# Attention and feed-forward block, one sequence per core: steps in pairs, scores up to four steps ahead, w2 not centred

**Profiler page.** The page is one execution under the profiler, slowest core; times in us unless marked ns, Lnnn a source line. Parts: engine busy times, 40 slices in busy tenths (PEclk is TensorE's granted clock), DMA queues, the critical chain, the costliest instruction groups (busy, mean ns, idle before and its releaser), DMA issues.

```text
span 56.4 us, 1240 instructions; the slowest of 8 cores (55.8 to 56.4 us)
## 1 busy us (share of the span) xinstructions
PE 48.5 (86%) x400; PEld 39.7 (70%) x400; DVE 40.5 (72%) x163; ACT 35.0 (62%) x115; POOL 30.7 (54%) x47
## 2 busy tenths in 40 slices
PE   0999989979999999999959936999998999699900
PEld 0988968638696868888737716877875879589900
DVE  0023757875999979689999999979978875663520
ACT  4400348998999785959295669594939790808000
POOL 5924303519998494969488449998095100303030
PEclk9999999999999999999999999999999999999999
DMA  0576999992000000000000000000000000000101
GB/s 0 105 108 130 261 328 319 330 342 81 0 0 0 17 0 0 6 0 0 0 0 0 0 0 0 12 0 0 0 0 0 0 12 0 0 0 0 47 0 47
DMA packets 1573, 3.02 MB, mean 54 GB/s; under 512 B 160, under 2 KB 1056, under 8 KB 1568
## 3 DMA queue, kind: packets, MB, share of 16 engines
q1 hardware_dynamic: 1568, 2.96, 18.3%
HBM read 2.83 MB, written 0.13 MB: 52 GB/s over the span
## 4 chain that ended last, share of the span: by engine, by line
PE 43%; DVE 21%; DMA 11%; issue 8%; POOL 8%; SPq 2%; ACT 1%; POOLq 1%; DVEq 0%
DMA w_sb<-w_qkv 11%; PE bank L761 8%; PE bank L779 7%; DVE probs L491 6%; PE bank L814 6%; POOL probs L293 6%; PE bank L793 5%; PE bank L733 3%; PE bank L743 2%; PE bank L734 2%; PE bank L735 2%; DVE qk_lo L482 2%; PE bank L744 2%; PE bank L745 2%; PE bank L849 2%
## 5 line engine op out<-in xcount | busy, mean ns | idle before, releaser
L379 ACT ACTIVATE probs<-probs,neg_max 128x256 f32<-128x256 f32 (+1 forms) x32 | 14.4, 451 | 6.5 <-DVE neg_max L491 6.5
L293 POOL TENSOR_TENSOR probs<-probs,inv_total 128x512 f32<-128x512 f32 (+1 forms) x15 | 12.6, 846 | 7.2 <-DVE inv_total L498 7.2
L491 DVE CUSTOM_DVE_ANT_0 probs<-bank,mask 128x256 f32<-128x256 f32 (+1 forms) x32 | 9.8, 351 | 2.1 <-PE bank L761 1.8
L779 PE MATMUL bank<-ident,probs 128*128 128x128 f32 x48 | 8.0, 287 | 1.5 <-POOL probs L293 1.4
L779 PEld LDWEIGHTS bank<-ident,probs 128*128 128x128 f32 x48 | 5.1, 141 | 3.8 <-POOL probs L293 2.4
L793 PE MATMUL bank<-probsT,v_sb 128*64 128x128 f32 x96 | 7.5, 283 | 0.0
L863 PE MATMUL bank<-ident 128*128 128x128 f32 x24 | 5.7, 414 | 1.5 <-POOL ident L261 1.4
L863 PEld LDWEIGHTS bank<-ident 128*128 128x128 f32 x24 | 5.1, 316 | 1.8 <-POOL ident L261 1.4
L351 ACT ACTIVATE w_hi<-w_sb 128x128 fp32r<-128x128 f32 (+2 forms) x8 | 2.9, 410 | 5.6 <-DMA w_sb<-w_qkv 5.6
L391 ACT COPY probsT<-bank 128x256 f32<-128x256 f32 x18 | 5.7, 371 | 0.7 <-PE bank L779 0.4
L379 ACT ACTIVATION_READ_ACCUMULATOR probs<-probs,neg_max 128x1 f32 x32 | 6.1, 190 | 0.0
(11 more groups left out here) (104 smaller groups left out, 106.1 us busy)
## 6 DMA issues: line engine op xcount, KB each, us to landing
w_sb<-w_qkv SPq DMA_DIRECT2D x1, 768.0 KB, 8.4
wo_sb<-w_out SPq DMA_DIRECT2D x1, 512.0 KB, 9.8
wf_sb<-w_ffn SPq DMA_DIRECT2D x1, 512.0 KB, 10.6
w_sb<-w_qkv SPq DMA_DIRECT2D x2, 192.0 KB, 5.3
w_sb<-w_qkv SPq DMA_DIRECT2D x1, 384.0 KB, 6.9
x_sb<-x SPq DMA_DIRECT2D x1, 128.0 KB, 3.1
out<-y SPq DMA_DIRECT2D x2, 64.0 KB, 1.6
col_sb<-columns SPq DMA_DIRECT2D x1, 71.0 KB, 9.5
```

Of the source, the lines that this page charges most:

```text
L293: nc.gpsimd.tensor_tensor(p_, p_, inv_total[:, s].unsqueeze(2).to_broadcast([P, 2, keys(s)]), ALU.mult).then_inc(probs_ready, 1)
L379: nc.scalar.activation(p_, p_, ACT.Exp, bias=neg_max[:, s, h:h + 1], scale=-1.0, accum_out=total[:, s, h:h + 1]).then_inc(exp_done, 1)
L491: nc.vector.tensor_tensor_reduce(out=probs[:, s, h, 0:k], in0=ps_score[s][h][:, 0:k], in1=mask[:, 2 * P - k:], scale=1.0, scalar=MASKED, o ...
L779: last = nc.tensor.transpose(ps_T[s][:, o:o + P], probs[:, s, h, kt * P:(kt + 1) * P], ident[:])
```

**Starting point.**

| what | value |
|---|---|
| median of 3 executions | 58.31 us (57.91 to 58.38) |
| the profiled execution: its own time | 58.44 us |
| its span | 56.4 us (cores 55.8 to 56.4) |
| busy TensorE, VectorE | 47.9 us (85%), 40.4 us (72%) |
| busy ScalarE, GpSimd | 35.0 us (62%), 30.7 us (54%) |
| chain of waits, by engine | PE 43%, DVE 21%, DMA 11%, issue 8%, POOL 8% |
| granted TensorE clock | 1.0 of full speed on all cores |

**Computes.**

```python
x = x + attn(layernorm(x), w_qkv, w_out)      # causal, softmax(q k^T / sqrt(64)) v, then w_out
h = layer_norm(layernorm(x), ln1_g, ln1_b)
h = einsum('bsd,hd->bsh', h, ternary_quant(w1)) + b1   # ternary: -s, 0 or s, s = mean |w|
h = gelu(h, approximate=False)
h = layer_norm(h, ln2_g, ln2_b)               # over the 512 hidden values
x = x + einsum('bsh,dh->bsd', h, ternary_quant(w2)) + b2
```

**Patch.** The calls of every engine are written out one by one in a new order; the loops over steps are gone. In the first tile, too, two steps are made and masked together, each pair of scores in one bank; in the second tile scores are made up to four steps ahead. The probabilities of steps 12 and 13 are copied by VectorE, not ScalarE. The sums of absolute weights go from VectorE to ScalarE. The gain factors are formed late, just ahead of the first affine_h. w2 is no longer centred: TensorE forms the sums over w2 by eight matmuls with the factors broadcast along the free axis, and the mean times the row of gains is subtracted from the result of down instead.

```diff
...
+    LATE = (STEPS - 4, STEPS - 3)
...
     def tile_of(s):
...
     def key_tiles(steps):
...
-        return sum(keys(s) for s in range(steps)) // P
+        return sum(keys(s) for s in range(steps) if s not in LATE) // P
...
-        ps_score = [(bank[4], bank[6]) if s > PAIRS and s % 2 else (bank[0], bank[1]) for s in range(STEPS)]
+        def score_bank(s, h):
+            if s < PAIRS:
+                return bank[h][:, s % 2 * S:][:, 0:S]
+            return bank[h if s // 2 % 2 else (4, 6)[h]][:, s % 2 * P:][:, 0:P]
+        ps_score = [[score_bank(s, h) for h in range(2)] for s in range(STEPS)]
...
         def in_pair(s):
...
-        ps_T = [bank[2 + s % 2] if s < PAIRS else bank[{STEPS - 2: 0, STEPS - 1: 1}.get(s, 2)] for s in range(STEPS)]
+        ps_T = [bank[2 + s % 2] if s < PAIRS else bank[{STEPS - 2: 6, STEPS - 1: 4}.get(s, 2)] for s in range(STEPS)]
...
-        ps_out = [bank[{STEPS - 2: 6, STEPS - 1: 4}.get(s, 5)][:, (P if PAIRS - 2 <= s < STEPS - 2 and s % 2 else 0):][:, 0:P]
+        ps_out = [bank[{STEPS - 2: 0, STEPS - 1: 1}.get(s, 5)][:, (P if s < STEPS - 2 and s % 2 else 0):][:, 0:P]
...
+            def weight_sum(n):
+                act.wait_ge(ffn_loaded, 16)
+                nc.scalar.activation(absolute[:, n], wf_sb[:, n], ACT.Abs, accum_out=abs_sum[:, n:n + 1]).then_inc(abs_done, 1)
             def gelu(f):
...
             def mask_and_max(s):
...
-                dve.wait_ge(scores_made, s + 1)
+                dve.wait_ge(scores_made, s + 1 if s < 2 else s + 2 - s % 2)
...
-                    nc.vector.tensor_tensor_reduce(out=probs[:, s, h, 0:k], in0=ps_score[s][h][:, 0:k],
+                    nc.vector.tensor_tensor_reduce(out=probs[:, s, h, 0:k], in0=ps_score[s][h],
...
+            def late_probsT_copy():
+                dve.wait_ge(probsT_made, STEPS - 2)
+                both = bank[2][:].rearrange("p (s c) -> p s c", s=2)
+                nc.vector.tensor_copy(probsT[:, STEPS - 4:STEPS - 2, 0:2 * P], both).then_inc(late_probsT_ready, 1)
             def out_copy(s):
...
-            def weight_sum(n):
-                dve.wait_ge(ffn_loaded, 16)
-                nc.vector.tensor_reduce(abs_sum[:, n:n + 1], wf_sb[:, n], mybir.AxisListType.X, ALU.add,
-                                        apply_absolute_value=True).then_inc(abs_done, 1)
             def weight_means():
...
+            def weight_gains():
+                dve.wait_ge(inv_scale_ready, 1)
...
-            def add_shift(c):
-                chunk, factor = tern[:, 1, c * P:(c + 1) * P], gc2[:, 1, c:c + 1]
-                into = w2_sum[:, 1] if c == HC - 1 else shift_sum[:, c]
-                if c == 0:
-                    nc.vector.tensor_scalar(into, chunk, factor, None, ALU.mult).then_inc(shift_summed, 1)
-                else:
-                    dve.wait_ge(shift_summed, c)
-                    nc.vector.scalar_tensor_tensor(out=into, in0=chunk, scalar=factor, in1=shift_sum[:, c - 1],
-                                                   op0=ALU.mult, op1=ALU.add).then_inc(shift_summed, 1)
-            def centre_w2():
+            def w2_rows():
...
-                nc.vector.scalar_tensor_tensor(out=w2_centred[:],
-                                               in0=ps_w2[:, 0:E].unsqueeze(1).to_broadcast([P, HC, E]),
-                                               scalar=-1.0 / HID, in1=w2_gain[:], op0=ALU.mult,
-                                               op1=ALU.add).then_inc(w2_ready, 1)
-            def sum_bias():
-                dve.wait_ge(w2_summed, 1)
-                nc.vector.tensor_tensor(bias_row[:], ps_w2[:, E:2 * E], b2_row, ALU.add).then_inc(bias_ready, 1)
+                nc.vector.tensor_copy(gain_row[:], ps_w2[:, 0:E])
+                nc.vector.tensor_tensor(bias_row[:], ps_w2[:, E:2 * E], b2_row, ALU.add).then_inc(rows_ready, 1)
...
             def ln2(f):
...
-                if f == 0:
-                    dve.wait_ge(w2_summed, 1)
...
             def residual(f):
-                dve.wait_ge(bias_ready, 1)
+                dve.wait_ge(rows_ready, 1)
...
             def ln3(f):
...
+                nc.vector.tensor_scalar(neg_mean[:, f:f + 1], sums, -1.0 / HID, None, ALU.mult).then_inc(mean_ready, 1)
+            def subtract_mean(f):
+                dve.wait_ge(mean_ready, f + 1)
+                dve.wait_ge(down_made, HC * (f + 1))
+                nc.vector.scalar_tensor_tensor(out=centred[:, f], in0=gain_row[:], scalar=neg_mean[:, f:f + 1],
+                                               in1=ps_down[f], op0=ALU.mult, op1=ALU.add).then_inc(centred_ready, 1)
...
             def output(f):
...
-                dve.wait_ge(down_made, HC * (f + 1))
-                nc.vector.scalar_tensor_tensor(out=y[:, f], in0=ps_down[f], scalar=r3[:, f:f + 1],
+                dve.wait_ge(centred_ready, f + 1)
+                nc.vector.scalar_tensor_tensor(out=y[:, f], in0=centred[:, f], scalar=r3[:, f:f + 1],
...
             def scores(s):
...
-                if s >= 1:
-                    pe.wait_ge(scores_masked, 2 * s if s <= PAIRS else 2 * s - 2)
+                if 1 <= s < PAIRS:
+                    pe.wait_ge(scores_masked, 2 * (s if s == 1 else s - s % 2))
+                elif s >= PAIRS + 2:
+                    pe.wait_ge(scores_masked, 2 * max(PAIRS, s - s % 2 - 2))
...
-                        last = nc.tensor.matmul(ps_score[s][h][:, 0:k], a[d], c[d], start=n == 0, stop=n == len(terms) - 1)
+                        last = nc.tensor.matmul(ps_score[s][h], a[d], c[d], start=n == 0, stop=n == len(terms) - 1)
...
             def transpose_probs(s):
...
-                if s >= STEPS - 2:
-                    pe.wait_ge(scores_masked, 2 * STEPS - 2)
-                elif s >= 2:
+                if 2 <= s < STEPS - 2:
...
             def weigh_values(s):
...
-                if s >= STEPS - 2:
-                    pe.wait_ge(scores_masked, 2 * STEPS)
-                elif s > 0:
-                    pe.wait_ge(outT_ready, s if s <= PAIRS - 2 else s - s % 2)
+                if 2 <= s < STEPS - 2:
+                    pe.wait_ge(outT_ready, s - s % 2)
+                if s in LATE:
+                    pe.wait_ge(late_probsT_ready, 1)
...
-                    pe.wait_ge(probsT_ready, key_tiles(s) + kt + 1)
+                    if s not in LATE:
+                        pe.wait_ge(probsT_ready, key_tiles(s) + kt + 1)
...
             def w2_sums():
-                pe.wait_ge(gain_summed, 1)
-                pe.wait_ge(shift_summed, HC)
-                pe.wait_ge(h_normed, 1)
-                nc.tensor.matmul(ps_w2, ones[:], w2_sum[:].rearrange("p n e -> p (n e)"), start=True,
-                                 stop=True).then_inc(w2_summed, 1)
+                pe.wait_ge(tern_ready[1], 1)
+                pe.wait_ge(gain_ready, 1)
+                pe.wait_ge(h0_ready, 1)
+                for n in range(2):
+                    for c in range(HC):
+                        last = nc.tensor.matmul(ps_w2[:, n * E:(n + 1) * E], gc2[:, n, c:c + 1].to_broadcast([P, P]),
+                                                tern[:, 1, c * P:(c + 1) * P], start=c == 0, stop=c == HC - 1)
+                last.then_inc(w2_summed, 1)
...
             def transpose_h(f):
...
             def up(f, chunks):
...
-                pe.wait_ge(probsT_ready, key_tiles(STEPS - 2 + 2 * f))
+                pe.wait_ge(late_probsT_ready, 1)
...
             def gram(f, chunks):
-                if f == 0:
-                    pe.wait_ge(probsT_ready, key_tiles(STEPS))
...
             def down(f, chunks):
-                pe.wait_ge(w2_ready, 1)
+                pe.wait_ge(w2_gained, 1)
+                pe.wait_ge(gelu_done, HC * (f + 1))
...
-                    nc.tensor.matmul(ps_down[f], gT[:, f, c, 0:P], w2_centred[:, c], start=c == 0,
+                    nc.tensor.matmul(ps_down[f], gT[:, f, c, 0:P], w2_gain[:, c], start=c == 0,
...
             def keep_warm(n):
```

More of the change, by code:

```diff
@@ L97, in build_block @@
         col_sb = sb("col_sb", [P, 2 + 3 * HC + E])
+        absolute = sb("absolute", [P, 2, HID])
         abs_sum = sb("abs_sum", [P, 2])
@@ L124, in build_block @@
         r3 = sb("r3", [P, QT])
+        neg_mean = sb("neg_mean", [P, QT])
+        centred = sb("centred", [P, QT, E])
         y = sb("y", [P, QT, E])
@@ L201, in build_block @@
         w2_gained = sem("w2_gained")
[L202 to L204 removed]
         w2_summed = sem("w2_summed")
[L206 to L207 removed]
+        rows_ready = sem("rows_ready")
+        mean_ready = sem("mean_ready")
+        centred_ready = sem("centred_ready")
         ln2_step = sem("ln2_step")
@@ L324, in ln3_power @@
                 nc.gpsimd.tensor_tensor(r3[:, f:f + 1], var3[:, f:f + 1], neg_half[:, 0:1], ALU.pow).then_inc(r3_ready, 1)
[L326 to L340, removed]
+            k_low(0)
+            k_low(1)
+            k_low(2)
+            join_qk(0)
+            k_low(3)
+            normalise(0)
+            normalise(1)
+            v_low(1)
```

(281 more changed lines are left out.)

44 lines of the change are left out of this document (3 added, 41 removed).

**Estimate beforehand.** The prediction took TensorE to bound the kernel from 9.5 to 44.3 us, but for one stretch where VectorE is busy; gains of 1.9 us less costs of 0.6 us made -1.3 us, hence 57.0 us, range 55.8 to 58.5.

**Outcome.** Run time went down by 6.0%.

| kernel | us, median (range) | ratio to before, 95% interval |
|---|---|---|
| before (one execution more than in the table above) | 58.34 (57.91 to 58.38) | |
| after | 54.76 (54.42 to 55.13) | 0.9403 (0.9364 to 0.9442) |

The change makes the kernel 3.6 us faster, 2.3 us more than forecast and outside the range. The page of the kernel after, of the slowest core: busy time with its share of the span, TensorE's 40 slices, and the chain of waits by engine.

What follows compares the result with a forecast made beforehand.

Steps and rivals of the forecast that it cites:

- TensorE bounds the kernel and idles for want of VectorE between the tiles: From 23.4 to 34.2 us TensorE works 8.72 of 10.80 us, VectorE 10.14; about 2.1 us of idle TensorE can be had.
- scores up to four steps ahead and work taken off VectorE: From 23.4 to 34.2 us, feeding ScalarE and GpSimd earlier and relieving VectorE wins back 1.6 of 2.1 us.
- the 1.4 us wait: TensorE's longest wait in the steps, for a normalised step from GpSimd, which hangs on VectorE's masks and reciprocals.
- 1.9 us of TensorE's idle time come back: 1.6 us between the tiles, from 23.4 to 34.2 us, and 0.3 us in the first tile from steps in pairs.
- a gain above 2.5 us is unlikely: Whole kernel: with TensorE this full, a gain of more than 2.5 us was called unlikely.
- the 0.5 us wait for the gelu: TensorE's wait for the first gelu, inside which part of the eight small matmuls for w2's sums was to run.
- the sums of w2 cost eight small matmuls, 0.3 us net: Eight small matmuls on TensorE, partly inside its 0.5 us wait for the first gelu, cost net 0.3 us.
- gain factors and row copies cost 0.3 us at the end: Gain factors ahead of the first h0T cost 0.2 us; row copies and mean subtraction near the end 0.1 us.
- The feared way to the other side: First tile: ScalarE takes two absolute sums, 0.8 us each; exponentials and copies slip, 59.1 us; slower by over 1%: 0.15.

**Why the prediction missed.**

The main cause of the 3.6 us is the new order of calls. With the order alone, w2 centred and the absolute sums on VectorE as before, the kernel took 55.52 us against 58.28 (ratio 0.9528, 0.9485 to 0.9571). With the change of w2 alone, in the old order, it took 59.38 against 58.23. The order, the change of w2 and the absolute sums on ScalarE together give 54.76 (ratio 0.9403, 0.9364 to 0.9442).

- **Forecast: faster, because TensorE bounds the kernel and idles for want of VectorE between the tiles.** Right as to TensorE: it worked 8.72 of 10.80 us from 23.4 to 34.2 us and works all of them now. What it lacked there was VectorE's results in the right order, not VectorE's time: with all of VectorE's work put back the stretch stays full, and VectorE is busy 9.83 of 10.80 us in it on core 0, where it was 10.49 before.
- **Forecast: what fills that stretch is scores up to four steps ahead and work taken off VectorE.** Neither is needed for it. With the scores made only as far ahead as before, and all engines ordered to match, the kernel took 56.45 us, 1.7 more than after, but that stretch stayed full; the loss came at 39 us and later. With all of VectorE's sums put back it stayed full too. No run took both away at once, so that either would do is not ruled out. What the two share with the kernel after is the pairing in the first tile and the order around it; which call of these does it was not taken apart further. Moving only the ternary passes of the kernel before behind a reciprocal shortened the 1.4 us wait to 0.9 and left the time at ratio 0.9997.
- **Forecast: 1.9 us of TensorE's idle time come back, and with TensorE this full a gain above 2.5 us is unlikely.** This is the step that failed. The idle time was sized too low, and TensorE's busy time was taken for a floor that an order of calls cannot lower. On one core the gaps between its matmuls fell from 4.1 to 0.5 us, 3.6 and not 1.9; among them are short stalls that the forecast left out and the 0.5 us wait for the gelu, which it used only to hide the sums of w2. All matmuls but the sums of w2 got 1.7 us shorter as well, where the forecast had nothing. Of this, 1.0 us is the hidden part of six waits that are gone: a matmul's row is 0.28 us long and the next one otherwise starts after 0.11 us, so each wait costs 0.17 us beyond its gap. The remaining 0.7 us fits the changes of shape: matmuls of 64 rows (scores), of 64 columns (weighing) and of the full array follow one another with a cost at each change, 35 changes before at 0.135 us on average, 27 after at 0.16, which puts the saving between 0.4 and 1.1 us. That grouping by shape matters is shown by the kernel after with pairs taken apart on TensorE alone: with 13 changes more it took 57.6 us, 2.9 above the kernel after, a little over half of it around the changes and the rest in waits that came with them.
- **Forecast: the sums of w2 cost eight small matmuls, 0.3 us net.** Mis-sized: a float32 matmul is issued as two, so 16 instructions took 1.79 us against 0.44 before. In the old order the change of w2 makes the kernel 1.1 us slower. In the new order, together with the absolute sums, it pays 0.7 us (ratio 0.9528 without, 0.9403 with, and the intervals do not meet). With w2 centred there, TensorE waits 1.1 us for the second tile's normalised rows (hn) with nothing left to do but gram, and 0.4 us each for normalised and for copied probabilities. Without the centring the sixteen instructions fill the first of these waits, so they cost little, and the other two are gone.
- **Forecast: gain factors and row copies cost 0.3 us at the end.** The factors took 0.22 us each where they stand now, with no TensorE wait behind them. From the last matmul to the end of the span it is 3.0 us on one core, 2.7 before, so the mean's subtraction costs about 0.2 us there, where 0.1 was forecast. The sum of the two is no more than forecast.
- **The feared way to the other side: ScalarE overrun by the absolute sums.** They took 0.63 + 0.19 us each, and ScalarE was busy 13.35 of 13.90 us in the first tile on a core without a late transfer, but TensorE waited for it nowhere. With them on VectorE and w2 centred the kernel took 55.52 us, with them on ScalarE and w2 centred 55.44: no difference that can be told.

The Trainium skill, "TensorEngine Tiling (Array Packing)", section "Key Properties", says that changing the tiling mode drains TensorE, whereas another tile of the same mode does not. The traces agree: score instructions are 0.068 us apart in a run of sixteen, 0.105 us when every four stand between full-array projections.

**What to carry to other kernels.**

Before calling a full TensorE a floor, count how often its matmuls change shape, and group calls of one shape. Change the order of in-order engines together, as moving the scores on two of the four and leaving ScalarE's calls made 66 us out of 55, and judge an offload only in the order in which it will run: leaving w2 uncentred cost 1.1 us in the old order, and in the new one it paid 0.7 together with the absolute sums. Look for a gain in the sum of gaps and work on the bounding engine, not in its longest wait, and count a wait by how much later the next matmul starts, not by the gap alone.

**What the runs showed of the hardware.**

- A change among 64*128, 128*64 and 128*128 matmuls (rows and columns of the array in use) cost TensorE 0.12 to 0.16 us: 0.135 us as the mean excess over the steady pace at the 35 changes of the kernel before, 0.16 us at the 27 of the kernel after, and about 0.12 us for each of the 13 that were added by taking pairs apart.
- A TensorE wait costs more than its gap. In the kernel before, core 0, the longest gap between the steps is 1.42 us, and the matmul behind it starts 1.69 us after the one ahead of it, where 0.11 us is the pace: the wait costs 1.58 us.

```profile
32.13 0.27 PE L779 MATMUL bank<-ident,probs 128*128 128x128 f32 x1
33.82 0.44 PE L779 MATMUL bank<-ident,probs 128*128 128x128 f32 x2 [1.42 <-POOL probs L293]
```

- Tiny VectorE instructions took longer beside GpSimd's additions. In the kernel before, core 0, GpSimd adds from 25.59 to 27.00 us; the first two gain factors take 0.7 us and more beside it, and the third, of the same shape as the second, takes 0.22 us as it ends. In the kernel after, with GpSimd idle, all three take 0.22 us. The timeline:

```profile
25.59 1.41 POOL L299 TENSOR_TENSOR qk_whole<-qk_hi,qk_lo 128x256 f32<-128x256 f32 x2
```

```profile
25.64 0.71 DVE L550 TENSOR_SCALAR gc<-col_sb,inv_scale 128x2 f32<-128x2 f32 x1
26.26 0.77 DVE L552 TENSOR_SCALAR gc<-col_sb,inv_scale 128x4 f32<-128x4 f32 x1
26.95 0.22 DVE L553 TENSOR_SCALAR gc<-col_sb,inv_scale 128x4 f32<-128x4 f32 x1
```

- With the scores made less far ahead on TensorE and VectorE while ScalarE's calls stayed as they were, the engines waited for one another. TensorE worked 4.66 of 8 us at full clock (2.4 GHz), and in the next 8 us its granted clock was 0.52 on average, with whole stretches at 0.50 (1.2 GHz); part of that run's 66.2 us is this.
